# The first tile's convolution moves from VectorE to TensorE in a Mamba-2 layer with a ternary FFN

## Chip, cores and metric

One Trainium2 chip, one core. The metric is the device time of one execution in microseconds (us); the median of the runs counts. The engines are TensorE (PE; its weight loads, PEld, have rows of their own), VectorE (DVE), ScalarE (ACT), GpSimd (POOL) and SyncE (SP), which issues the DMAs.

## What is computed

The input is u, 4 sequences of 1024 tokens with 512 features. A Mamba-2 mixer and a gated FFN with ternary weights follow each other, each with a residual and a layer norm. Cut to what matters here:

```python
zxbcdt = u @ W_in.T                      # z 1024, xBC 1280, dt 16 columns
xpad = jnp.pad(xBC, ((0, 0), (3, 0), (0, 0)))
xBC = sum(xpad[:, w:w + l, :] * conv_w[:, w] for w in range(4)) + conv_b
xBC = silu(xBC)                          # x 1024, B 128, C 128
...                                      # chunked state-space scan: y
y = rmsnorm(y * silu(z)) * norm_w @ W_out.T
x = layernorm(u + y)
up, gate = x @ ternary(W_up).T, x @ ternary(W_gate).T
out = layernorm(x + (silu(up) * gate) @ ternary(W_down).T)
```

The convolution runs along the tokens: each channel has four taps, and a token needs the three tokens ahead of it.

## The kernel before

The 4096 tokens are 8 tiles of 512 (t), and a tile is 4 chunks of 128 (c). Channels lie on the partitions, 128 at a time: xBC has 10 blocks (m), first B, then C, then x 0 to 7. Precision is kept by splitting fp32 operands into two fp16 parts, three products for each pair; a few products are true fp32.

A block of the mixer goes through these steps. `xp` (PE, L614): 12 matmuls 128x512 into a PSUM bank. `xp` (ACT, L1297 and L1302): a scaled copy into `pre`, which has two buffers and room for a halo of three tokens, and a second copy with the last tap and the bias into `acc`. `conv` (DVE): two copies of 3 columns carry the halo (L1015, L1017), and three SCALAR_TENSOR_TENSOR add the other taps to `acc` (L1019). `conv` (ACT, L1309): a Tanh. `silu` (DVE, L1034). `tr` (PE, L670; not for C): four transposes into a bank, and ACT copies them out (L1321). In tile 0 each `tr` is preceded by six small fp32 products that only keep PE busy (`keep_warm`, L607; the counts are in `WARM`).

Tile 0 shares its time with the preparation of the weights. ACT and DVE split W_in in 11 pieces and z in 4 (`inw`, L1241 and L904), W_out in 8 blocks (`outw`, L1263 and L934), and make the FFN's weights ternary (`ffw m i`: four sums of absolute values on ACT, L1273; one mean by way of PE, L624; four roundings on DVE, L949; four signs on ACT, L1280). A scale that needs a maximum or sum over all partitions goes DVE, PE (`ones` times a spread column, L624), DVE (L816 and the small lines behind it).

Behind the mixer comes the loop over chunks: `gate` (PE, 12 matmuls L614, for each half of z), `decay` (PE L719, ACT Exp L1361, DVE L1088), `y_state`, `new_state`, `y_chunk` (PE L730, L741, L751), `project` (PE L762), then the FFN of the tile before (PE L775, L788). PE, ACT, DVE, POOL and SP each run one queue strictly in order, and wait on semaphores.

The order of a queue is a sort. A list (`PLAN`) gives each step a due time, the running sum of PE costs in `LENGTH`; each engine adds its own lag from the tables `LAG` (and, for the steps of the start, `LAG0`) and sorts; steps of one kind keep their order. PSUM has two rings of four banks, `psM` and `psF`; a step takes the next bank of its ring in PE's order, and waits until that bank's holder of four takes ago is freed. So the first `gate` takes the bank that the last `tr` of the mixer held.

In tile 0 the queues end the mixer thus, before the change. PE: ... xp 7, xp 8, xp 9, tr 5, z sum, tr 6, dec, cs, tr 7, tr 8, tr 9, sum of ffw 0, sum of outw, cb, gate. ACT: ... conv 7, z piece, tr 5, tr 6, conv 8, cs, dec, z piece, ffw 0.0 to 0.2, conv 9, z piece, cs_split, z piece, tr 7, ffw 0.3, tr 8, three signs, outw (4 blocks), tr 9, sign, outw (4 blocks), ffw 1.0, gate.

Of the kernel before, what the change touches and what calls it, by code (L numbers as in the profile page):

```python
# [65 lines left out]
def build(nc, u, uT, W_inT, conv_w, conv_b, dt_bias, A_log, Dp, norm_w, W_outT, W_upT, W_gateT, W_downT, out):  # L66
# [26 lines left out]
    with ExitStack() as ctx:  # L93
# [301 lines left out]
        for c in range(NC):  # L395
# [15 lines left out]
            "DVE": dict(cb=0.4, cs=6.1, cs_split=6.8, dec=8.2, decay=-0.5, down=0.5, dt_first=-0.3,  # L411
                dt_second=6.4, ffn_last=0.7, gate=-0.5, new_state=0.4, project=2.1, scale_z=-8.1, silu=1.2,
                tr=6.3, turn_y=1.6, u_split=-0.8, up=2.7, xdt=-1.6, y_chunk=-3.2, y_state=-1.6),
            "ACT": dict(conv=1.9, cs=1.9, cs_split=2.5, dec=-6.8, decay=-0.4, dt_first=0.5, ffn_store=4.6,
# [11 lines left out]
                ffw2_round=-0.3, ffw2_round_5=-11.3, gate=2.6, gate_1=-0.4, gate_2=1.8, gate_3=0.4, inx=-0.1,
                inx_0=-0.5, inx_1=-0.8, inx_10=-14.2, inx_11=-1.2, inx_2=0.1, inx_6=0.4, inz=-0.5,
                new_state=5.7, new_state_2=-0.7, new_state_3=3.7, outw_0=-2.5, outw_2=-2.9, outw_6=-2.7,
                outw_7=0.1, project_0=1.3, project_2=1.5, project_3=0.5, res=16.8, rms=-0.5, scale_z=4.5,
                silu_0=-0.4, silu_1=2.9, silu_3=2.2, silu_4=2.6, silu_5=-1.3, silu_6=-1.0, skip=0.6, tr_0=-1.8,  # L430
                tr_1=5.0, tr_3=-1.1, tr_6=-2.3, tr_8=0.4, turn_x1=-0.1, u_scale=0.9, u_split=1.3, x1_norm_1=0.2,
                x1_norm_3=-5.0, xdt_0=-0.5, xp_3=-2.7, xp_7=3.4, xp_8=-0.1, xp_9=-10.4, xs=-0.7, y_chunk_0=0.6,
                y_chunk_1=-0.2, y_chunk_2=0.2, y_chunk_3=0.6, y_state=-2.0, y_state_0=5.9, y_state_1=0.1,
                y_state_3=5.4),
            "PE": dict(cb=0.7, cs=-1.0, dec=-1.1, decay=-0.8, ffw0_abs=6.3, ffw0_round=-0.3, ffw1_abs=-3.5,
                ffw1_round=4.3, ffw2_abs=8.8, ffw2_round=-1.3, gate=0.1, inx=12.3, new_state=-0.8, turn_x1=7.7,
                turn_y=24.3, u_scale=3.4, xw=1.0, y_chunk=-1.0, y_state=-2.7),
            "DVE": dict(cb=-0.1, conv=-1.7, cs=0.3, dec=0.6, decay=-1.7, dt_first=0.1, dt_second=-0.6,
                ffw0_abs=-1.3, ffw0_abs_1=0.7, ffw0_abs_2=-0.6, ffw0_abs_3=-8.8, ffw0_abs_4=2.4,
                ffw0_round_5=-6.5, ffw0_round_8=-4.8, ffw1_abs=-22.0, ffw1_abs_0=-0.6, ffw1_abs_1=4.5,  # L440
                ffw1_abs_2=1.0, ffw1_abs_3=-8.8, ffw1_abs_4=-18.0, ffw1_round=-0.2, ffw1_round_5=4.2,
                ffw1_round_6=1.1, ffw1_round_7=-3.2, ffw1_round_8=-1.6, ffw2_abs=4.7, ffw2_abs_0=0.9,
                ffw2_abs_1=-7.5, ffw2_abs_2=0.5, ffw2_abs_4=-3.1, ffw2_round=-1.7, ffw2_round_6=1.0,
                ffw2_round_7=-20.0, ffw2_round_8=6.0, gate=1.0, inx=1.4, inx_0=-0.2, inx_1=-1.8, inx_10=-7.0,
                inx_11=2.2, inx_2=-2.6, inx_3=-0.1, inx_5=0.1, inx_6=-2.8, inx_7=-21.4, inx_8=0.5, inx_9=2.7,
                inz=0.3, new_state=-0.5, outw_0=-1.5, outw_1=-1.4, outw_2=-0.7, outw_4=0.1, outw_6=2.0,
                scale_z=-5.1, silu=-0.2, tr=1.0, turn_x1=1.5, u_scale=2.4, xdt=-2.3, xw=2.5, y_chunk=0.7),
            "ACT": dict(conv=0.1, cs=-0.7, dec=-0.4, decay=-0.7, dt_first=-1.5, ffw0_abs=-0.1,
                ffw0_abs_1=3.1, ffw0_abs_2=-1.2, ffw0_abs_4=0.5, ffw0_round_6=-6.2, ffw0_round_7=-0.7,
                ffw0_round_8=0.1, ffw1_abs=0.2, ffw1_abs_1=-1.4, ffw1_abs_2=-3.6, ffw1_abs_4=-1.3,  # L450
                ffw1_round=-1.8, ffw1_round_7=-35.7, ffw1_round_8=0.9, ffw2_abs=3.7, ffw2_abs_0=-0.3,
                ffw2_abs_4=-4.5, ffw2_round=2.4, ffw2_round_5=-1.3, ffw2_round_6=4.5, ffw2_round_7=5.7,
                ffw2_round_8=0.1, inx=1.8, inx_0=-2.4, inx_1=-5.2, inx_10=4.5, inx_11=25.4, inx_2=-0.6,
                inx_3=-0.6, inx_4=1.6, inx_6=1.1, inx_7=-23.9, inz=0.1, outw_0=-0.9, outw_1=-1.1, outw_2=-24.9,
                outw_4=-2.0, outw_5=0.5, outw_6=0.7, outw_7=-21.6, rms=-0.1, rms_scale=-0.5, tr=0.6,
                turn_y=-9.2, x1_norm=-0.3, xp=2.0),
            "POOL": dict(new_state=-9.1, project=14.0, rms=2.4, skip=2.8),
            "SP": dict(cs_split=-6.0, ffn_store=-0.6, ffw0_abs=-13.6, ffw0_round=3.4, ffw1_abs=-12.7,
                ffw1_round=-6.5, ffw2_abs=3.8, inx=-10.4, inz=23.3, load_uT=-2.6, outw=-11.6, res=-10.0,
                turn_x1=-3.0, turn_y=-4.7),  # L460
# [72 lines left out]
        for what, *a in order("PE"):  # L533
# [16 lines left out]
            elif what == "ffw":  # L550
                if a[1] == W_PIECES:
                    hold(psM, "wsum", sum_of["ffn", a[0]])
            elif what == "xp":
                hold(psM, "xp", *a)
            elif what == "tr":
                hold(psM, "tr", a[0], turned.index(a[1]))
            elif what == "dt_first":
                hold(psM, "dtp", a[0])
            elif what == "cs":
                hold(psM, "cs", a[0])  # L560
            elif what == "dec":
                hold(psM, "dec", a[0])
            elif what == "cb":
                hold(psM, "cb", k)
            elif what == "gate":
                hold(psM, "z", k, a[2])
            elif what == "decay":
                for r in range(4):
                    hold(psF, "dk", k, r)
            elif what == "y_state":  # L570
                hold(psM, "yo", k, 0)
                hold(psM, "yo", k, 1)
            elif what == "new_state":
                hold(psM, "ns", k, 0)
                hold(psM, "ns", k, 1)
            elif what == "y_chunk":
                hold(psM, "yc", k, a[2])
            elif what == "project":
                hold(psF if last and a[0] + 1 < NT else psM, "po", k)
            elif what == "up" and len(columns(*a)) == 1 or what == "up_part" and a[2] == 0:  # L580
                ring = psM if len(columns(*a[:2])) == 2 else psF
# [9 lines left out]
        def tensor_program():  # L591
# [60 lines left out]
            def xp(t, n):  # L652
# [150 lines left out]
        def vector_program():  # L803
# [201 lines left out]
            def conv(t, m):  # L1005
# [421 lines left out]
        def pool_program():  # L1427
# [236 lines left out]
```

## Time and profile before

| | |
|---|---|
| median of 3 runs | 1629.13 us (1626.23 to 1630.52) |
| the profiled execution | 1626.43 us, its span 1625.2 us |
| busy in the span | PE 1546.9 us (95%), DVE 1197.0 (74%), ACT 696.5 (43%), POOL 403.5 (25%) |
| the chain that ended last | PE 81%, DVE 12%, ACT 3% |

A span is what the profiler recorded between the first and the last instruction; the rest of the execution's time lies around it. A busy PE is one with a matmul under way; the granted clock says at what speed. Shares over the whole span are averages over stages with different limits, so a stage is read from its own windows.

### The profile page before, as it was taken

To read this page: it belongs to the slowest core of one execution; us is meant where nothing else is said; L and a number is where in the kernel's file an instruction comes from. 1 tells how busy PE (TensorE), PEld (TensorE's weight loads), DVE (VectorE), ACT (ScalarE), POOL (GpSimd) and SP (SyncE) were. 2 spreads that over 40 slices of the span, in tenths; PEclk is the share of its full clock that TensorE was granted. 3 is DMA by queue.
4 is the path that set the end of the run, shared out by engine and by line. 5 is a ranking of instruction groups with operands and counts; after the bars stand their busy time and mean duration, and the time that the engine had idled before them with its cause. 6 is when DMAs were issued, how large, how long until landed. Compare 5 with 4: busy or idle time off the path is not lost.

```text
span 1625.2 us, 21765 instructions
## 1 busy us (share of the span) xinstructions
PE 1546.9 (95%) x8114; PEld 812.0 (50%) x8114; DVE 1197.0 (74%) x2046; ACT 696.5 (43%) x1079; POOL 403.5 (25%) x415
## 2 busy tenths in 40 slices
PE   5769999999999999999999999999999999999998
PEld 2535554455445554455544555455454555445543
DVE  6988885878758786687867787587875778667555
ACT  5776653335423453334533254234533245333222
POOL 1025200451004500263001620045100550026201
PEclk9889999999999999999999999999999999999999
DMA  7135101122011210112010210112201121002200
GB/s 274 52 131 142 34 7 41 27 52 40 1 40 41 51 27 5 37 46 59 14 40 17 62 34 7 40 27 52 40 1 41 46 51 23 15 1 52 66 1 26
DMA packets 126984, 71.61 MB, mean 44 GB/s; under 512 B 108960, under 2 KB 109472, under 8 KB 125856
## 3 DMA queue, kind: packets, MB, share of 16 engines
q1 hardware_dynamic: 126880, 70.23, 16.4%
q8 instruction: 64, 1.05, 0.3%
q14 instruction: 40, 0.33, 0.1%
HBM read 36.26 MB, written 8.39 MB: 27 GB/s over the span
## 4 chain that ended last, share of the span: by engine, by line
PE 81%; DVE 12%; ACT 3%; issue 2%; SPq 1%; DMA 1%; POOL 0%; DVEq 0%; ACTq 0%; POOLq 0%
PE psF L775 24%; PE psM L614 20%; PE psF L788 12%; PE psM L762 8%; PE psM L751 7%; PE psM L741 2%; PE psF L762 2%; PE psM L730 2%; PE psM L670 2%; PE psF L719 1%; DVE work L1088 1%; DVE work L1133 1%; DVE work L1171 1%; DVE work L1165 1%; ACT hid L1396 1%
## 5 line engine op out<-in xcount | busy, mean ns | idle before, releaser
L775 PE MATMUL psF<-x1T,Wup 128*128 128x512 f16 (+2 forms) x1040 | 238.9, 372 | 4.2 <-DVE work L1165 2.7
L775 PE MATMUL psF<-x1T,Wgate 128*128 128x512 f16 (+2 forms) x1040 | 238.8, 372 | 0.0
L788 PE MATMUL psF<-Wdown,hid 128*128 128x512 fp8e4 x1024 | 228.7, 379 | 0.8 <-DVE hid L1175 0.8
L614 PE MATMUL psM<-uTs,Win 128*128 128x512 f16 x960 | 217.7, 382 | 7.9 <-DVE Win L904 4.2
L1175 DVE TENSOR_TENSOR hid<-work,hid 128x512 f16<-128x512 f32 x128 | 98.1, 766 | 136.8 <-ACT hid L1396 136.8
L1469 POOL TENSOR_TENSOR work<-xtok,dts 128x1024 f32<-128x1024 f32 x28 | 53.4, 1907 | 584.9 <-ACT xtok L1321 584.9
L614 PE MATMUL psM<-Win,uTs 128*128 128x512 f16 (+1 forms) x1152 | 191.9, 314 | 4.8 <-ACT xtok L1321 4.8
L1019 DVE SCALAR_TENSOR_TENSOR work<-work,cw 128x512 f32<-128x512 f32 x240 | 179.8, 749 | 5.7
L1405 ACT ACTIVATE work<-psF,wsc 128x512 f32<-128x512 f32 x126 | 86.6, 688 | 208.6 <-PE psF L775 207.7
L775 PEld LDWEIGHTS psF<-x1T,Wgate 128*128 128x128 fp8e4 x1040 | 100.6, 98 | 117.2
L788 PEld LDWEIGHTS psF<-Wdown,hid 128*128 128x128 f16 x1024 | 99.6, 98 | 118.2 <-DVE hid L1175 4.1
L775 PEld LDWEIGHTS psF<-x1T,Wup 128*128 128x128 fp8e4 x1040 | 100.5, 98 | 112.9 <-DVE work L1165 3.2
L614 PEld LDWEIGHTS psM<-uTs,Win 128*128 128x128 f16 x960 | 93.6, 98 | 118.4 <-issue 12.9
L614 PEld LDWEIGHTS psM<-Win,uTs 128*128 128x128 f16 x1152 | 87.2, 99 | 94.2 <-issue 11.7
L762 PE MATMUL psM<-Wout,work 128*128 128x512 f16 x600 | 133.6, 379 | 0.0
L1508 POOL TENSOR_SCALAR st<-st 128x1 f32<-128x1 f32 x64 | 37.4, 585 | 377.5 <-DVE st L1138 376.4
L751 PEld LDWEIGHTS psM<-work 128*128 128x128 f32 x1024 | 119.7, 192 | 16.0 <-issue 12.6
L1396 ACT ACTIVATE hid<-work 128x512 f16<-128x512 f32 x128 | 80.1, 626 | 100.7 <-DVE work L1171 100.4
L751 PE MATMUL psM<-work 128*128 128x64 f32 x1024 | 118.7, 273 | 1.6 <-DVE work L1088 1.6
L1369 ACT ACTIVATE work<-work 128x1024 f16<-128x1024 f32 x32 | 33.8, 1056 | 191.6 <-DVE work L1126 191.6
L1191 DVE SCALAR_TENSOR_TENSOR x<-psF,wsc,x 128x512 f32<-128x512 f32 x64 | 47.9, 749 | 84.3 <-PE psF L788 84.3
L1133 DVE SCALAR_TENSOR_TENSOR work<-work,st 128x1024 f16<-128x1024 f32 x32 | 55.5, 1735 | 61.9 <-ACT work L1376 61.9
(201 smaller groups left out, 2262.4 us busy)
## 6 DMA issues: line engine op xcount, KB each, us to landing
uTf<-in_uT SPq DMA_DIRECT2D x8, 1024.0 KB, 5.6
res<-in_u SPq DMA_DIRECT2D x32, 256.0 KB, 3.2
out_y<-x SPq DMA_DIRECT2D x32, 256.0 KB, 2.4
hid<-in_W_inT SPq DMA_DIRECT2D x4, 512.0 KB, 8.3
work<-in_W_inT SPq DMA_DIRECT2D x1, 2048.0 KB, 9.5
hid<-in_W_upT SPq DMA_DIRECT2D x2, 1024.0 KB, 5.7
hid<-in_W_gateT SPq DMA_DIRECT2D x2, 1024.0 KB, 6.4
hid<-in_W_downT SPq DMA_DIRECT2D x2, 1024.0 KB, 6.6
```

What stands on the lines that cost most here:

```text
L614: i = mm(bank, w if channels_out else x, x if channels_out else w, start=(kd == 0 and wi == ui), stop=(kd == KD - 1 and wi == 1))
L751: i = mm(bank[:, (h - w * HW) * HD:(h - w * HW + 1) * HD], Lm[:, h, :], xdt[:, h * HD:(h + 1) * HD], start=True, stop=True)
L762: i = mm(bank[:, :], yT[:, yi * XT + x, :], Wout[:, wi, x, :], start=(x == 0 and yi == wi), stop=(x == XT - 1 and yi == 1))
L775: ins = mm(bank[:, a:b], Wm[:, kd, e * P:(e + 1) * P], x1T[:, i, kd, a:b], start=(kd == 0 and i == 0), stop=(kd == KD - 1 and i == 1))
L788: ins = mm(bank[:, :], hid[:, i, n, c * P:(c + 1) * P], Wdown[:, h * EH + n, :], start=(n == 0 and i == 0), stop=(n == EH - 1 and i == 1))
L1019: ins = v.scalar_tensor_tensor(acc[:, r, :], pre[:, s, 1 + tap:1 + tap + T], cw[:, ct, tap:tap + 1], acc[:, r, :], ALU.mult, ALU.add)
L1133: v.scalar_tensor_tensor(lo, y, st[:, t % 2, c, 1:2], hi, ALU.mult, ALU.subtract).then_inc(sem["y_lo"], 1)
L1175: v.tensor_tensor(hid[:, 1, e % EH, :], fh[:, b, :], hid[:, 0, e % EH, :], ALU.subtract).then_inc(sem["hid_lo"], 1)
L1191: v.scalar_tensor_tensor(x1[:, c, :], bank_of["dn", t, h, c][:, :], FS, x1[:, c, :], ALU.mult, ALU.add).then_inc(sem["ff_sum"], 1)
L1396: act(hid[:, 0, e % EH, :], fh[:, e % 2, :], ACT.Copy).then_inc(sem["hid_hi"], 1)
L1405: act(fth[:, e % 2, :], bank_of["up", t, e][:, :], ACT.Tanh, scale=UP_T).then_inc(sem["ff_tanh"], 1)
L1469: g.tensor_tensor(heads(xs, H), heads(xtok[:, c, :], H), dts[:, 8, ch].unsqueeze(2).broadcast_to([P, H, HD]), ALU.mult).then_inc(sem["xs_d ...
```

## The change

For tile 0, DVE's three products of a block go. POOL gets a step `conv`: four products of the identity with a tap's column, 128x128, written into `S` (free until the first state; two sets of four). PE gets a step `conv`: four fp32 products of such a diagonal with `pre` shifted by the tap, summed in a bank of `psF`. ACT no longer makes its second copy from the `xp` bank; it makes one from the new bank with the bias, ahead of the Tanh. The new semaphore `taps` takes the place of `conv` for tile 0, `diags` says that diagonals are there. The other tiles are as before.

```diff
+        def diag(m, tap):
+            n = m % 2 * TAPS + tap
+            return S[:, n * P:(n + 1) * P]
...
+        def conv_done(t, n):
+            if t == 0 or t == 1 and n <= 0:
+                return sem["taps"], n + CT * t
+            return sem["conv"], n + CT * (t - 1)
...
-        WARM = {'wsum': 0, 'tr': 6, 'y_state': 0, 'new_state': 0, 'y_chunk': 11, 'turn_y': 24, 'turn_x1': 1}
+        WARM = {'wsum': 0, 'tr': 0, 'y_state': 2, 'new_state': 0, 'y_chunk': 10, 'turn_y': 23, 'turn_x1': 9}
...
+            "cv": lambda t, m: ("conv_tanh", m + 1),
...
+            elif what == "conv":
+                if a[0] == 0:
+                    hold(psF, "cv", *a)
...
+            def conv(t, m):                                   # PE
+                if t:
+                    return
+                pe.wait_ge(sem["diags"], m + 1)
+                pe.wait_ge(sem["xp_out"], 2 * m + 2)
+                pe.wait_ge(sem["halo_new"], m + 1)
+                bank = take("cv", t, m)
+                for tap in range(TAPS):
+                    i = mm(bank[:, :], diag(m, tap), pre[:, m % 2, 1 + tap:1 + tap + T], start=(tap == 0),
+                           stop=(tap == HALO))
+                i.then_inc(sem["taps"], 1)
...
             def conv(t, m):                                   # DVE
-                ve.wait_ge(sem["conv"], g + m - 1)
+                ve.wait_ge(*conv_done(t, m - 1))
...
                 v.tensor_copy(halo[:, ct, :], pre[:, s, 1 + T:1 + T + HALO]).then_inc(sem["halo_new"], 1)
+                if t == 0:
+                    return
                 for tap in range(HALO - 1, -1, -1):
...
             def xp(t, n):                                     # ACT
-                se.wait_ge(sem["conv"], g + n - 1)
+                se.wait_ge(*conv_done(t, n - 1))
...
+                act(pre[:, n % 2, 1 + HALO:1 + HALO + T], bank[:, :], ACT.Copy,
+                    scale=comb if ct >= XT else comb_x(t)).then_inc(sem["xp_out"], 2 if t == 0 else 1)
+                if t == 0:
+                    return
...
             def conv(t, m):                                   # ACT
+                se.wait_ge(*conv_done(t, m + 1))
+                if t == 0:
...
+                    act(acc[:, m % 4, :], bank[:, :], ACT.Identity, bias=cb[:, ct:ct + 1])
+                    act(tnh[:, m % 2, :], bank[:, :], ACT.Tanh, bias=cb[:, ct:ct + 1]).then_inc(sem["conv_tanh"], 1)
+                    return
...
+            def conv(t, m):                                   # POOL
+                if t:
+                    return
+                po.wait_ge(sem["small_done"], 1)
+                po.wait_ge(sem["taps"], m - 1)
+                for tap in range(TAPS):
+                    i = g.tensor_scalar(diag(m, tap), ident[:, :], cw[:, block[m], tap:tap + 1], None, ALU.mult)
+                i.then_inc(sem["diags"], 1)
```

(The notes behind a `#` name the engine and are added here.) The lags are set anew: nearly all of `LAG0`, and of `LAG` two numbers (`dec` on DVE 8.2 to 7.6, `cs` on ACT 1.9 to 1.7). Sorted by due time and lag, the queues of tile 0 read, after the change:

- PE: setup, xp 0, x sum, xp 1, xp 2, xp 3, conv 0, conv 1, conv 2, tr 0, xp 4, conv 3, xp 5, tr 2, xp 6, conv 4, tr 3, conv 5, conv 6, dt_first, tr 4, xp 7, xp 8, xp 9, conv 7, tr 5, z sum, tr 6, conv 8, cs, dec, conv 9, tr 7, tr 8, tr 9, sum of ffw 0, sum of outw, cb, gate; from there on the order is that of before.
- ACT: ... xp 9, conv 7, tr 5, z piece, tr 6, conv 8, cs, dec, ffw 0.0 to 0.2, z piece, conv 9, cs_split, tr 7, z piece, z piece, ffw 0.3, tr 8, three signs, outw (4 blocks), tr 9, outw (4 blocks), ffw 1.0, gate, with the fourth sign (ffw 0.8) behind the gate.
- DVE: ... conv 7, dt_second, silu 6, z scale, conv 8, silu 7, conv 9, z piece, silu 8, cs, outw.1, z piece, silu 9, dec, cs_split, z piece, z piece, roundings of ffw 0, ... outw.6, cb, xdt, decay, gate, gate, y_chunk (first half), outw.7, new_state, y_chunk (second half). Before, outw.7 stood ahead of cb, and new_state behind both halves.
- POOL: conv 0, the memset of the halo, conv 1 to conv 9, then as before, with xs of chunk 1 ahead of rms of chunk 0, and project of chunk 0 ahead of new_state of chunk 2.
- SP: cs_split (12 DMAs) ahead of the loads of the second FFN matrix; turn_y of chunk 0 ahead of the loads res 0 and 1; some loads of the third matrix one place later or earlier.
- In tiles 1 to 7 `dec` moves one place ahead of a `silu` on DVE.

## Rows read from the trace of the kernel before

**Rows 1.** Windows: stretch, its length, busy (x count) by engine, PE clock, DMA, GB/s.
```profile
40.00:60.00 20.00, 18.58 (x157) 12.65 (x156) 18.70 (x47) 14.52 (x27) 0.00 (x0) 1.00 0.25 95
60.00:80.00 20.00, 12.32 (x86) 10.89 (x85) 18.87 (x33) 18.07 (x24) 0.00 (x0) 0.82 0.03 11
80.00:100.00 20.00, 8.38 (x29) 4.09 (x30) 15.36 (x28) 15.29 (x16) 3.90 (x2) 0.58 0.61 220
100.00:120.00 20.00, 17.54 (x101) 11.29 (x98) 19.01 (x25) 13.66 (x21) 7.44 (x5) 1.00 0.19 47
...
220.00:260.00 40.00, 40.00 (x202) 20.15 (x201) 28.98 (x55) 15.55 (x27) 0.00 (x0) 1.00 0.01 2
```

**Rows 2.** Chain that ended last, in time, around the first gate: start, us, what.
```profile
92.95 0.49 ACT xtok L1321
93.57 4.33 PE psM L614 x12
```

**Rows 3.** Groups by line in 0 to 330 us (tiles 0 and 1): L1019.
```profile
L1019 DVE SCALAR_TENSOR_TENSOR work<-work,cw 128x512 f32<-128x512 f32 x60 | 45.0, 749 | 1.4
```

**Rows 4.** The same chain: PE's steps at full clock.
```profile
22.21 2.59 PE psM L614 x12
...
150.29 1.77 PE psM L741 x4
...
180.20 1.72 PE psM L741 x4
...
206.87 0.44 PE psM L670 x4
...
223.83 0.61 PE psM L696 x6
...
227.90 0.89 PE psM L688 x8
```

**Rows 5.** Timeline of PE: start, us, instruction, count: dt_first.
```profile
47.84 1.35 PE L614 MATMUL psM<-Win,uTs 128*128 128x16 f16 x48
```

**Rows 6.** Timeline of ACT in the mixer's tail: weight sum, Tanh, z piece, sign, Wout.
```profile
67.33 1.91 ACT L1273 ACTIVATE Wup<-fst 128x2048 fp8e4<-128x2048 f32 x1
...
73.01 0.62 ACT L1309 ACTIVATE work<-work 128x512 f32<-128x512 f32 x1
...
75.09 1.14 ACT L1241 ACTIVATE Win<-work,wsc 128x1024 f16<-128x1024 f32 x1
...
84.71 2.00 ACT L1280 ACTIVATE Wup<-fst,wsc 128x2048 fp8e4<-128x2048 f32 x1 [5.62 <-DVE fst L949]
...
90.40 2.54 ACT L1263 ACTIVATE Wout<-x,nw 128x512 f16<-128x512 f32 x4
```

**Rows 7.** Timeline of DVE there: last silu, ffw sum, rounding, out scale, Wout.
```profile
76.44 0.68 DVE L1034 SCALAR_TENSOR_TENSOR work<-work 128x512 f32<-128x512 f32 x1
...
81.26 0.15 DVE L941 TENSOR_REDUCE wsc<-wsc 128x1 f32<-128x4 f32 x1
...
83.39 1.29 DVE L949 TENSOR_SCALAR fst<-fst,wsc 128x2048 f32<-128x2048 f32 x1
...
89.37 0.23 DVE L928 TENSOR_SCALAR nw<-nw,wsc 128x8 f32<-128x8 f32 x1
...
95.97 4.14 DVE L934 SCALAR_TENSOR_TENSOR Wout<-x1T,nw,Wout 128x512 f16<-128x512 f32 x4 [2.01 <-ACT Wout L1263]
```

**Rows 8.** Timeline of POOL: a 128x128 select, a product, the slowest small TENSOR_SCALAR.
```profile
1.23 0.30 POOL L1437 TENSOR_SCALAR_AFFINE_SELECT ident<-ones 128x128 f32<-128x128 f32 x1
...
110.91 1.90 POOL L1469 TENSOR_TENSOR work<-xtok,dts 128x1024 f32<-128x1024 f32 x1
...
141.27 1.09 POOL L1508 TENSOR_SCALAR st<-st 128x1 f32<-128x1 f32 x1
```

**Rows 9.** Timeline of DVE: one product of 128x128, alone and beside POOL.
```profile
8.68 0.29 DVE L841 TENSOR_SCALAR spread<-ident,sc 128x128 f32<-128x128 f32 x1
...
111.07 1.82 DVE L841 TENSOR_SCALAR spread<-ident,sc 128x128 f32<-128x128 f32 x1
```

More of the change, by code:

```diff
@@ L426, in build @@
[L426 to L460, printed above, removed]
+                conv_6=-2.4, cs=0.8, decay_0=-0.1, decay_1=0.1, decay_2=2.2, dt_first=2.4, dt_second=1.9,
+                ffn_store=-2.0, ffw0_abs_1=-28.9, ffw0_abs_4=0.7, ffw0_round_6=-2.6, ffw1_abs=1.2,
@@ new lines, in build @@
+            "ACT": dict(conv=0.1, cs=-1.1, dec=-0.4, decay=-0.7, dt_first=1.3, ffw0_abs=-0.1,
+                ffw0_abs_0=0.2, ffw0_abs_1=3.1, ffw0_abs_2=-3.2, ffw0_abs_4=-6.1, ffw0_round_6=-6.3,
+                ffw0_round_7=-1.8, ffw0_round_8=5.8, ffw1_abs=0.2, ffw1_abs_1=-1.4, ffw1_abs_2=-3.0,
+                ffw1_abs_3=1.1, ffw1_abs_4=-0.8, ffw1_round=-1.6, ffw1_round_6=0.4, ffw1_round_7=-35.7,
+                ffw2_abs=4.3, ffw2_abs_0=-0.3, ffw2_abs_3=0.3, ffw2_abs_4=-16.8, ffw2_round=2.4,
+                ffw2_round_5=-1.3, ffw2_round_6=4.5, ffw2_round_7=8.5, ffw2_round_8=0.1, inx=1.8, inx_0=-1.3,
+                inx_1=-6.7, inx_10=4.5, inx_11=25.4, inx_2=-0.6, inx_3=-0.6, inx_4=1.2, inx_6=1.1, inx_7=-24.3,
+                inz=0.6, outw_0=-1.5, outw_1=-1.1, outw_2=-24.9, outw_4=-2.1, outw_5=0.5, outw_7=-24.1,
+                rms=-0.1, rms_scale=-0.5, tr=0.6, turn_y=-12.0, x1_norm=-0.3, xp=2.0),
@@ L461, in build @@
+            "POOL": dict(conv=-7.9, new_state=-5.6, project=9.5, rms=4.0, skip=1.6, xs=-4.0),
+            "SP": dict(cs_split=-4.4, ffn_store=-0.6, ffw0_abs=-9.0, ffw0_round=1.9, ffw1_round=0.9,
+                ffw2_abs=-7.9, inx=-4.5, inz=41.5, load_uT=-2.6, outw=-13.5, tr=-1.7, turn_x1=-5.9,
+                turn_y=-4.7),
         }
-        WARM = {'wsum': 0, 'tr': 6, 'y_state': 0, 'new_state': 0, 'y_chunk': 11, 'turn_y': 24, 'turn_x1': 1}
+        WARM = {'wsum': 0, 'tr': 0, 'y_state': 2, 'new_state': 0, 'y_chunk': 10, 'turn_y': 23, 'turn_x1': 9}
@@ L793, in ffn_last @@
                 down(t, 1, c)
-            does = dict(setup=setup, xw=xw, inw=inw, outw=outw, ffw=ffw, u_scale=u_scale, xp=xp, tr=tr, dt_first=dt_first,
+            does = dict(setup=setup, xw=xw, inw=inw, outw=outw, ffw=ffw, u_scale=u_scale, xp=xp, conv=conv, tr=tr, dt_first=dt_first,
                         cs=cs_, dec=dec_, cb=cb_, gate=gate, decay=decay, y_state=y_state, new_state=new_state, y_chunk=y_chunk,
@@ L1518, in ffn_last @@
                 row_scale(t, c, "out_mv", "out_nm")
-            does = dict(setup=setup, fresh=fresh, xs=xs_,
+            does = dict(setup=setup, conv=conv, fresh=fresh, xs=xs_,
                         new_state=new_state, skip=skip, rms=rms, project=project_out, ffn_last=ffn_last)
```

45 lines of the change are left out of this document (35 added, 10 removed).

## Prediction, made before the changed kernel was run

> **What bounds the kernel now.** I read the windows first, for where TensorE (PE) is not full. From 220 us on it is busy 40.0 of 40 us, and the first 100 us are where it idles: 7.7 us of 60 to 80 and 11.6 us of 80 to 100, at a mean granted clock of 0.82 and 0.58 of full speed [rows 1]. There VectorE (DVE) is the full engine, 18.7 to 19.0 of 20 us in three of the four windows shown up to 120 us [rows 1]. A change to tile 0's mixer can therefore act on one date only: when the first gate matmul of chunk 0 starts, at 93.57 us. Behind it comes a chunk loop in which DVE is full (19.0 of 20 us), and behind that PE is. The chain of waits says what releases that gate: not DVE but ScalarE (ACT), whose copy of the last transpose (L1321, 92.95) frees the PSUM bank [rows 2]. The 30 convolution instructions that go are 749 ns each [rows 3]: 30 x 0.749 = 22.5 us of DVE. The question is whether the gate gets those 22.5 us.
>
> **PE's queue before that gate.** Durations at full clock, from the chain: a projection (xp, 12 matmuls) 2.59 us; two fp32 products 128x128 by 128x512 (four records, new weights for each product) 1.72 us in one piece and 1.77 in another, so 0.86 to 0.89 each; a transpose step 0.44; cs 0.89 and dec 0.61 [rows 4]; dt_first 1.35 less its overlap, 1.2 [rows 5]. A convolution of one block is four fp32 products: 3.44 us, and ten of them 34.4 us. No row shows four of them summed into one bank with weights that GpSimd wrote, so I bound them by these two pieces, 34.4 to 35.4 us, and take the piece without a wait in it, 34.4.
>
> The first projection on the new queue that matters starts at 22.21 [rows 4]. From there to the end of conv 9, PE must do, in its own order: 9 xp, 23.3; 10 conv, 34.4; six transposes, 2.6; dt_first, 1.2; cs and dec, 1.5; one z sum, 0.25. Sum 63.3, so 85.5 at the earliest. Walking the waits adds little: ACT's xp(n) waits for conv n-2 (two buffers in pre), but PE has another step meanwhile. The one stall is conv 8: its halo copy stands on DVE behind the z scale, and that waits for PE's z sum; from the sum to the copy DVE needs seven small instructions, some 1.7 us, of which PE has 0.44 of work to do: 1.3 to 1.4 us. Without cs, dec and conv 9 the sum is 58.3, so conv 8 ends at 22.2 + 58.3 + 1.4 = 82.0, and conv 9 at 82.0 + 1.5 + 3.4 = 87.0. The keep-warm products of the transposes (54 calls) go; PE idled beside them, so they give nothing.
>
> **The tail, which is not moved forward.** In ACT's new order, conv 8 is followed by cs, dec, three weight sums (ffw 0.0 to 0.2), one z piece, and only then conv 9. By rows: 82.0 + Identity and Tanh 1.2 (a Tanh of 512 columns is 0.62, less the overlap) + 0.5 + 0.3 + three sums 5.7 (67.33 to 73.01) + a z piece 1.04 gives 90.7 (0.5 is a copy of 512 columns, 0.49 [rows 2], and dec is shorter); conv 9 there takes 1.2: 91.9 [rows 6]. DVE's last silu then ends at 92.6; before it ended at 77.1 [rows 7]. Next on ACT: cs_split 0.5, transpose copy 0.5, two z pieces 2.1, the fourth weight sum 2.0: 97.0. DVE waits for that sum; from the reduction to the first rounding it took 2.13 us (81.26 to 83.39), so 99.2; one rounding 1.2: 100.4 [rows 7]. ACT then signs three pieces, 5.7 us (84.71 to 90.40), 106.1, scales four Wout blocks, 2.46 us (90.40 to 92.86), and only then copies the last transpose: 109.1 [rows 6]. The out scale, 6.2 us behind the first rounding (83.39 to 89.6) [rows 7], is ready at 105.4, in time. So the gate starts at 109.2 against 93.57: **+15.6 us**. It starts cold again, since PE is idle ahead of it; its 4.33 us stays [rows 2].
>
> **Behind the gate.** DVE's order puts outw.7 (two Wout blocks, half of 4.14 us [rows 7]) and the two copies into S between the halves of y_chunk; this queue is full there, so I add 1 us (bounds 0 and 2.1: the copies come earlier than before). One keep-warm call less per y_chunk is a quarter of a product, 0.22 us [rows 4]; two more per y_state, hidden behind PE's wait for S. Net +0.5 to +1. ffw 0.8 on ACT moves behind the gate, 2 us off ACT, hidden. SP's moves are free: the 12 DMAs of cs_split now stand before the next weight load, which waits for the first sign anyway; turn_y stands ahead of two res loads, which are wanted a whole projection later. POOL's xs of chunk 1 moves ahead of rms 0; its product waits for the new state and ends about when rms can start. In later tiles dec moves one place ahead of a silu on DVE, which is not full there. Nothing behind the gate gives the delay back: DVE sets the loop up to about 170 us, then PE, and both only shift.
>
> **The builds on GpSimd.** The 40 builds are 128x128 products by a column. No row shows that form: an affine_select of 128x128 took 0.30 us; the slowest small TENSOR_SCALAR 1.09 us [rows 8]. Four take 1.2 to 4.4 us. Build m starts when conv m-2 ends, so it has conv m-1's 3.44 us to itself at least; at 0.30 it is hidden, at 1.09 it costs 1 us at conv 2 and at conv 6 each. I take 0.30, the nearest form. DVE: a 128x128 product that took 0.29 us alone took 1.82 us while GpSimd ran a product [rows 8, 9]. The Trainium skill ("SBUF — State Buffer", Who interferes with whom) speaks against the change here: a DVE instruction in a two-port mode and a GpSimd instruction exclude each other for the whole instruction, and the trace agrees. What it takes here is on DVE, which now waits for PE; only the first two builds, beside the DVE chain of 18 to 24 us, can cost PE up to 1 us.
>
> **Sum**, against the profiled execution (1626.4 us, 2.7 below the median of the three, 1629.1): 1626.4 + 15.6 + 0.7 = 1642.7. I say 1643. A measurement here tells about 0.3%, 5 us, from no change.
>
> **Rivals.**
> (a) Faster: DVE was the limit, it loses 22.5 us, and the tail slips under PE's convolutions. Then PE's own queue sets the gate: conv 9 at 87.0, three transposes 1.3, two sums and cb 0.7: 89.0, 4.6 earlier, and warm, 1.7 us less: 1620. The Trainium skill ("Perfetto Trace Analysis", Optimizing Scalar/DVE Operations) says offloading may make sense if DVE is saturated; by that rule this is the case. For it: DVE at 18.9 of 20 us [rows 1]. Against it: between conv 9 and the last transpose copy ACT's queue holds 13.8 us of work. It decides from the point where that copy ends before 93 us. Chance 0.05.
> (b) Half the tail overlaps: DVE and the weight sums are never waited for. Floor: conv 9 on PE at 87.0, ACT's own conv 9 and 13.8 us, the copy: 102.5, so +9: 1635. Chance 0.14.
> (c) Absorbed: as (b), and the loop behind gains back the few us that DVE idles in it (1.0 of 100 to 120 [rows 1], some 4 over four such stretches) and as much on PE: 1627 to 1631. For it: keep-warm calls are slack on PE. Against: DVE's queue is the limit there. Chance 0.05.
> (d) Builds and DVE exclude each other so often that diagonals come late: ten blocks at 1 to 2 us more on top of the forecast: 1653 to 1660. Chance 0.06.
> The forecast keeps 0.70. The change cannot fail to do what it says: tile 0 returns before the DVE products and the new PE step has no other source.
>
> **Numbers.** The range takes (b), the forecast with its bounds (0 to 1 for the products, 0 to 3 for the builds, 0 to 2.1 for outw.7, a run 1 us below to 2.7 us above the profiled one): 1633 to 1651; left out are (a), (c), most of (d). Faster by over 0.3%: (a), 0.05. Within: (c), 0.05. Slower: 0.90.
>
> **What would show it.** Right: PE nearly full from 22 to 87 us with conv steps of 3.44 us; no L1019 before tile 1; DVE idle in 24 to 90, waiting for PE and ACT; the last silu at about 92, the first gate at about 109, released by L1321; the first full PE window some 16 us later; the rest of the trace unchanged. Wrong: a gate before 95 us, ACT finding its weight sums done before conv 8, a product pitch other than 0.86, or TENSOR_SCALAR builds over 0.9 us.

## The result, and the profile after

The changed kernel takes 1649.42 us (median of 4 runs, 1647.08 to 1651.63), the kernel before 1628.05 (4 runs): ratio 1.0129, 95% interval 1.0116 to 1.0142. It is slower, by 21.4 us; the forecast was 1643. The profiled execution has a span of 1647.0 us (device time 1648.3 against 1626.4 before).

The windows of the changed kernel, columns as in [rows 1]:

```profile
20.00:40.00 20.00, 19.10 (x66) 8.53 (x65) 6.66 (x21) 7.27 (x12) 9.24 (x15) 1.00 0.81 319
40.00:60.00 20.00, 19.94 (x74) 9.43 (x73) 9.39 (x19) 9.90 (x18) 7.51 (x12) 1.00 0.01 1
60.00:80.00 20.00, 19.09 (x119) 9.98 (x118) 9.74 (x39) 12.36 (x22) 7.26 (x12) 1.00 0.28 106
80.00:100.00 20.00, 9.81 (x41) 5.79 (x39) 12.81 (x19) 15.64 (x21) 0.00 (x0) 0.79 0.01 1
100.00:120.00 20.00, 11.85 (x62) 7.38 (x63) 17.61 (x26) 18.70 (x22) 4.35 (x2) 0.70 0.45 160
120.00:140.00 20.00, 14.24 (x73) 8.48 (x73) 17.39 (x23) 10.71 (x15) 7.67 (x6) 0.99 0.40 105
```

PE and DVE have changed places. From 20 to 80 us PE, not DVE, is the full engine: 19.1 to 19.9 of 20 us, at the full granted clock, while DVE, before at 17.7 from 20 to 40 us and at 18.7 and 18.9 behind that [rows 1], falls to under 10. From 80 us on PE idles for 24 us up to 140; before, it idled for 19 us between 60 and 100 [rows 1]. The chain of waits tells why (start, us, what):

```profile
30.11 10.30 PE psF L686 x24
...
52.79 3.44 PE psF L686 x8
...
78.42 3.69 PE psF L686 x8
...
84.16 2.98 ACT Wup L1304 x3
...
92.54 0.49 ACT xtok L1365
...
99.17 1.30 DVE fst L978
...
102.40 3.07 ACT Wup L1311 x2
...
108.72 0.49 ACT xtok L1365
...
109.35 4.11 PE psM L630 x12
```

L686 is the convolution on PE; eight records make a block. It is the path up to 82.1 us. From there the path leaves PE and runs down ACT's queue: weight sums (L1304), rounding on DVE (L978), signs (L1311), the copy of the last transpose (L1365). The first gate (L630) starts at 109.35 us against 93.57 [rows 2], released by the same copy as before. From conv 9 on, the timeline of all engines reads (the columns of [rows 6], and what ended the idle time before it in brackets):

```profile
83.43 3.65 PE L686 MATMUL psF<-work,S 128*128 128x512 f32 x8
...
90.75 0.70 ACT L1350 ACTIVATE work<-psF,cb 128x512 f32<-128x512 f32 x1
...
92.10 0.68 DVE L1065 SCALAR_TENSOR_TENSOR work<-work 128x512 f32<-128x512 f32 x1
...
100.49 2.00 ACT L1311 ACTIVATE Wup<-fst,wsc 128x2048 fp8e4<-128x2048 f32 x1 [3.01 <-DVE fst L978]
...
106.18 2.54 ACT L1294 ACTIVATE Wout<-x,nw 128x512 f16<-128x512 f32 x4
...
109.85 4.49 DVE L963 SCALAR_TENSOR_TENSOR Wout<-x1T,nw,Wout 128x512 f16<-128x512 f32 x2
...
130.82 1.90 POOL L1540 TENSOR_TENSOR S<-S,dec 128x1024 f32<-128x1024 f32 x1 [1.16 <-PE psM L759]
130.88 2.93 DVE L1164 SCALAR_TENSOR_TENSOR work<-work,st 128x1024 f16<-128x1024 f32 x1 [1.40 <-ACT work L1420]
...
138.45 1.28 DVE L1129 TENSOR_TENSOR work<-psM,dec 128x512 f32<-128x512 f32 x2
139.18 4.12 PE L623 MATMUL psM<-ident,ones 128*128 128x128 f32 x20 [2.14 <-DVE work L1129]
```

The last four lines are the chunk loop. The y_chunks of the four chunks start at 118.98, 143.15, 165.36 and 189.86 us against 103.64, 124.80, 146.54 and 171.33 before, which is 15.3, 18.4, 18.8 and 18.5 us later, and the projection of chunk 3 at 211.2 against 192.1: +19.1. That stays +19.1 at the same projection of tiles 1, 2 and 3 and becomes +21.9 at that of tile 4, then +21.6. So the 21.9 us of this execution are 15.8 up to the gate, 3.3 in the loop behind it, and 2.8 far behind.

The builds, as a group by line (columns of [rows 3]):

```profile
L1507 POOL TENSOR_SCALAR S<-ident,cw 128x128 f32<-128x128 f32 x40 | 25.6, 659 | 45.1 <-PE psF L686 34.8 <-DVE cb L912 10.3
```

659 ns each, twice what the forecast took, and within its bounds.

### The profile page after: what moved, and what is told of

Read it like the earlier page. It is cut to its first block, busy times and chain, and to the rows that moved or that the text cites. A ratio compares the mean times of both kernels' runs of the same rounds, so it can differ in the third digit from the quotient of the medians.

```text
span 1647.0 us, 21751 instructions
## 1 busy us (share of the span) xinstructions
PE 1569.8 (95%) x8090; PEld 815.7 (50%) x8090; DVE 1178.7 (72%) x2016; ACT 696.9 (42%) x1079; POOL 427.1 (26%) x455
## 4 chain that ended last, share of the span: by engine, by line
PE 82%; DVE 9%; ACT 4%; issue 2%; SPq 1%; DMA 1%; POOL 1%; DVEq 0%; ACTq 0%; POOLq 0%
PE psF L804 24%; PE psM L630 20%; PE psF L817 12%; PE psM L791 7%; PE psM L780 6%; PE psM L770 2%; PE psF L791 2%; PE psM L759 2%; PE psF L686 2%; PE psM L699 2%; PE psF L748 1%; DVE work L1202 1%; DVE work L1196 1%; ACT hid L1440 1%; DVE work L1164 1%
## 5 line engine op out<-in xcount | busy, mean ns | idle before, releaser
L630 PE MATMUL psM<-uTs,Win 128*128 128x512 f16 x960 | 217.2, 381 | 4.6 <-DVE Win L933 4.2
L630 PE MATMUL psM<-Win,uTs 128*128 128x512 f16 (+1 forms) x1152 | 193.3, 316 | 9.1 <-ACT xtok L1365 4.8
L1050 DVE SCALAR_TENSOR_TENSOR work<-work,cw 128x512 f32<-128x512 f32 x210 | 157.3, 749 | 4.9
L804 PEld LDWEIGHTS psF<-x1T,Wup 128*128 128x128 fp8e4 x1040 | 100.4, 98 | 114.1 <-DVE work L1196 3.1
L630 PEld LDWEIGHTS psM<-uTs,Win 128*128 128x128 f16 x960 | 93.6, 98 | 114.8 <-issue 8.5
L630 PEld LDWEIGHTS psM<-Win,uTs 128*128 128x128 f16 x1152 | 87.3, 99 | 100.6 <-issue 13.8
```

What stands on the lines that cost most here:

```text
L630: i = mm(bank, w if channels_out else x, x if channels_out else w, start=(kd == 0 and wi == ui), stop=(kd == KD - 1 and wi == 1))
L804: ins = mm(bank[:, a:b], Wm[:, kd, e * P:(e + 1) * P], x1T[:, i, kd, a:b], start=(kd == 0 and i == 0), stop=(kd == KD - 1 and i == 1))
L1050: ins = v.scalar_tensor_tensor(acc[:, r, :], pre[:, s, 1 + tap:1 + tap + T], cw[:, ct, tap:tap + 1], acc[:, r, :], ALU.mult, ALU.add)
```

## The experiments

They were timed in three groups, each on one chip beside the kernel before, and each ratio is to that. Its median was 1627.24 us (7 runs, 1626.15 to 1628.96) beside the two products, the tail moved forward, the old order and the new order alone; 1627.68 (19 runs, 1626.16 to 1630.87) beside the swaps undone, the single diagonal and the first two splits; and 1627.56 (23 runs, 1626.34 to 1630.97) beside the others.

**What sets the gate: PE's products, or the tail behind them?** First, two of the four products of each block left out (taps 1 and 2 of tile 0 are not computed):

```diff
-                for tap in range(TAPS):
+                for tap in (0, HALO):
                     i = mm(bank[:, :], diag(m, tap),
```

> The changed kernel with taps 1 and 2 of tile 0's convolution left out on TensorE (two products a block in place of four; the diagonals are still built). T: TensorE has 17.2 us less to do, conv 9 ends at 71 to 76 us in place of 86.9, the first gate at 92 to 99, 1632 to 1639. Rival H (the hand-offs of a block between TensorE, ScalarE and VectorE set the pace, not the products): conv 9 moves by less than 6 us, gate not before 103, over 1643.

1638.22 us, ratio 1.0060 (1.0043 to 1.0077). Conv 9 and gate in PE's timeline:

```profile
70.15 1.94 PE L686 MATMUL psF<-work,S 128*128 128x512 f32 x4
...
96.06 4.79 PE L630 MATMUL psM<-Win,uTs 128*128 128x512 f16 x12 [4.77 <-ACT xtok L1365]
```

20 products of 0.86 us less are 17.2 us; conv 9 ends 15 us and the gate starts 13.3 us earlier. PE's products are on the path. Then all products kept, and steps of ACT, DVE and PE moved forward by hand (here four of them):

```diff
+        MOVES = {"ACT": [(("ffw", 0, 0), ("conv", 0, 4)), (("ffw", 0, 1), ("conv", 0, 4)),
+                         (("ffw", 0, 2), ("xp", 0, 9)), (("ffw", 0, 3), ("xp", 0, 9)),
...
```

> The changed kernel with the tail moved forward: ScalarE's four weight sums of the first FFN matrix and two z pieces ahead of conv 8, two signs ahead of conv 9, the last transpose copies ahead of the other signs and Wout blocks; VectorE's W_out sum, z pieces and two roundings ahead of the last silu. T with its second half (the tail behind the mixer, not the products alone, delays the gate): conv 9 still ends at 86 to 89 us, the gate starts at 93 to 99, 1633 to 1641. If the products alone delay it: gate not before 105, 1645 or more.

1639.89 us, ratio 1.0073 (1.0058 to 1.0088):

```profile
83.89 3.65 PE L696 MATMUL psF<-work,S 128*128 128x512 f32 x8
...
92.96 2.92 DVE L988 TENSOR_SCALAR hid<-hid,wsc 128x2048 f32<-128x2048 f32 x1
...
95.99 1.74 DVE L851 TENSOR_SCALAR spread<-ident,wsc 128x128 f32<-128x128 f32 x1
...
97.87 0.76 PE L650 MATMUL psM<-spread,ones 128*128 128x128 f32 x2 [7.07 <-DVE spread L851]
...
98.85 5.33 PE L640 MATMUL psM<-Win,uTs 128*128 128x512 f16 x12
```

Conv 9 ends within 0.5 us of where it did, the gate is 10.5 us earlier. So both parts of the path are shown: PE sets when the tail can start, and the order of the tail sets the rest. Even so the gate is 5.3 us later than before. PE's queue does not do that: PE is through with the last transpose at 90.8 and then idles 7.07 us, until DVE has the operand of W_out's sum; the gate now follows that sum. Two of DVE's instructions in that time run beside GpSimd's first products: a rounding takes 2.92 us in place of 1.28, and a 128x128 product 1.74 in place of 0.29 [rows 9].

**Are the order and the keep-warm products free?** The forecast said that the keep-warm calls at the transposes give nothing and that most moves are hidden. The changed kernel with `LAG`, `LAG0` and `WARM` of before:

```diff
-        WARM = {'wsum': 0, 'tr': 0, 'y_state': 2, 'new_state': 0, 'y_chunk': 10, 'turn_y': 23, 'turn_x1': 9}
+        WARM = {'wsum': 0, 'tr': 6, 'y_state': 0, 'new_state': 0, 'y_chunk': 11, 'turn_y': 24, 'turn_x1': 1}
...
```

> The change with the lags and keep-warm counts of before: the convolution of tile 0 on TensorE, but every queue in its old order (the six keep-warm products ahead of each transpose are back). Theory T (TensorE's 34.4 us of products make the mixer longer, and the tail of ScalarE and VectorE work follows it unmoved): conv 9 ends at 87 to 92 us, the first gate at 107 to 112, and the loop behind it takes as long as before, without the 3 us that the swapped order there costs: 1642 to 1648. Rival O (the new queue orders cost the time, the convolution itself gains): within 5 us of before, or faster.

1654.14 us, ratio 1.0160 (1.0145 to 1.0175). Both theories missed: the old order is slower still.

```profile
91.48 3.60 PE L685 MATMUL psF<-work,S 128*128 128x512 f32 x8
...
118.34 5.28 PE L629 MATMUL psM<-Win,uTs 128*128 128x512 f16 x12 [4.77 <-ACT xtok L1364]
```

Conv 9 ends 8 us later. PE is full up to there (20.00 of 20 us from 40 to 60 and from 60 to 80), and six groups of keep-warm products, 1.5 us each, stand in its queue ahead of conv 9. The old order came back with them, so the 8 us are not shown to be theirs alone. The loop, though, is as long as in the kernel before: 68.2 us from the first y_chunk to the fourth (129.79 to 198.03) against 67.7 (103.64 to 171.33); in the changed kernel it is 70.9. Now the reverse, the kernel before, its convolution on DVE, with the three tables of after, without and with the keep-warm calls at the transposes (`'tr': 0`, then `'tr': 6`):

> The kernel before with the new lags and keep-warm counts, the convolution still on VectorE. T: VectorE's mixer stays as it was, first gate at 92 to 97 us, and only the swaps behind the gate show: 2 to 6 us over before, 1630 to 1634. O: 15 to 21 us over before.

> The run with the kernel before in the new order, with the 54 keep-warm calls of the transposes put back. That run lost 5 us up to the gate (98.73) and 6 behind it, with TensorE at a mean granted clock of 0.83 in its mixer. Theory (the missing keep-warm products did it, the order is worth little): gate at 92 to 95, clock near 1.0 from 20 to 60 us, time 1627 to 1632. Rival (the order itself costs): gate at 97 or later, 1636 or more.

1639.72 us (1.0072, 1.0057 to 1.0087) without and 1638.27 (1.0060, 1.0047 to 1.0073) with them. The first fell between its two expectations; for the second the theory missed and the rival held (its gate but for 0.01 us). Windows and gates, first without:

```profile
40.00:60.00 20.00, 12.55 (x95) 6.95 (x94) 15.81 (x32) 13.06 (x25) 0.00 (x0) 0.74 0.07 22
60.00:80.00 20.00, 10.97 (x56) 7.20 (x53) 17.17 (x41) 14.27 (x20) 0.00 (x0) 0.74 0.20 85
...
98.73 5.17 PE L615 MATMUL psM<-Win,uTs 128*128 128x512 f16 x12 [4.77 <-ACT xtok L1322]
```

and with them:

```profile
40.00:60.00 20.00, 15.80 (x132) 10.85 (x131) 16.39 (x35) 13.69 (x24) 0.00 (x0) 0.91 0.10 34
60.00:80.00 20.00, 14.89 (x107) 12.37 (x105) 18.28 (x43) 14.87 (x21) 0.00 (x0) 0.92 0.17 73
...
96.99 4.57 PE L615 MATMUL psM<-Win,uTs 128*128 128x512 f16 x12 [4.78 <-ACT xtok L1322]
```

The keep-warm calls are worth a granted clock of 0.91 against 0.74 and 1.7 us at the gate of a kernel whose PE idles. With them, the new order alone still costs 3.4 us at the gate (96.99 against 93.57), and its loop takes 70.9 us from the first y_chunk to the fourth (107.09 to 177.96). So the loop is 67.7 and 68.2 us long in the old order and 70.9 and 70.9 in the new one, with the convolution on DVE and on PE: its 3.2 us come with the three tables, whoever makes the convolution. The other runs agree, with 68.2 to 69.6 by the old tables and 70.9 to 72.6 by the new ones, where no step behind the gate was moved by hand. The tables hold the loop's keep-warm counts too; no run changes those without the order.

**Which part of the order costs behind the gate?** From the first gate to the second y_chunk it is 31.23 us in the kernel before and 33.80 in the changed one. The three swaps of the forecast undone:

```diff
+        MOVES = {"DVE": [(("outw", 7), ("cb", 0, 0)), (("new_state", 0, 0), ("turn_y", 0, 0))],
+                 "POOL": [(("rms", 0, 0), ("xs", 0, 1))]}
```

> The changed kernel with the order behind the first gate put back: DVE makes outw.7 and the two S copies of chunk 0 where the kernel before has them, and POOL makes rms 0 ahead of xs of chunk 1. Theory (the swaps cost what arises between the first and the second y_chunk, 118.98 to 143.15 against 103.64 to 124.80): gate unchanged at 108.5 to 110, second y_chunk at 139.5 to 141.5, time 2 to 4 us under the changed kernel, 1645 to 1648. Rival (the cold spell of TensorE there does it, whatever the order): second y_chunk at 142.5 to 143.5, time within 1 us of the changed kernel.

1650.31 us, ratio 1.0136 (1.0121 to 1.0151), distance 34.58, loop 72.0 (120.52 to 192.49). My theory fell: the swaps by themselves are not the cause. Its rival, TensorE's half clock, held in the time and missed in the second y_chunk (144.18). The timeline showed outw.5 to 7 on DVE at 5.82 us, beside GpSimd's product, where the kernel before takes 4.14 behind it [rows 7]. What keeps DVE back there is ScalarE's ffw 0.8, which the new order puts behind the gate. So that was put back as well:

```diff
+                 "ACT": [(("ffw", 0, 8), ("outw", 5))],
```

> The changed kernel with the swaps behind the gate undone, and ScalarE's ffw 0.8 also put back ahead of its last Wout blocks, so that VectorE's outw.5 to 7 wait for them as in the kernel before and no longer run beside GpSimd's product (5.82 us there against 4.14). Theory (what is lost behind the gate is VectorE and GpSimd holding each other up, and TensorE's half clock that follows): first gate at 109 to 110, its distance to the second y_chunk 31 to 32 us (kernel before 31.23, changed kernel 33.80, swaps undone 34.58), time 1645.5 to 1648. Rival (the distance is set by something else that the change brought): 33.5 us or more, 1649 or more.

1649.57 us, ratio 1.0132 (1.0119 to 1.0145). The distance is 32.19, just outside the theory's 31 to 32, and the loop 69.9 us (119.15 to 189.05): 1.0 of its 3.2 us is given back, 2.1 against the run with the swaps alone. In the time nothing is seen of it; the theory's time missed. Of the rest, the timeline shows one collision more. In this run (GpSimd, then DVE):

```profile
131.73 1.90 POOL L1550 TENSOR_TENSOR S<-S,dec 128x1024 f32<-128x1024 f32 x1 [1.54 <-PE psM L769]
131.77 2.94 DVE L1120 TENSOR_TENSOR work<-xtok,dts 128x1024 f32<-128x1024 f32 x1
```

and in the kernel before:

```profile
116.26 1.22 DVE L1079 TENSOR_TENSOR work<-xtok,dts 128x1024 f32<-128x1024 f32 x1
116.28 2.96 POOL L1486 TENSOR_TENSOR S<-S,dec 128x1024 f32<-128x1024 f32 x1 [1.60 <-PE psM L730]
...
121.51 1.28 DVE L1098 TENSOR_TENSOR work<-psM,dec 128x512 f32<-128x512 f32 x2
```

The first two are the same two instructions as in that run; whichever starts second is held up, DVE by 1.7 us, GpSimd by 1.1. Before, DVE was first by 0.02 us; here it is second by 0.04. DVE is the engine that the loop waits for.

What follows on PE, in windows of the keep-warm products of chunk 1, in the changed kernel:

```profile
139.20:143.20 4.00, 4.00 (x21) 4.00 (x22) 3.90 (x7) 0.38 (x1) 2.50 (x2) 0.57 0.07 25
```

and in the kernel before:

```profile
122.20:124.90 2.70, 2.66 (x24) 2.66 (x24) 2.60 (x6) 0.00 (x0) 2.50 (x2) 1.00 0.00 0
```

The granted clock is 0.57 there, most of the time at the lower of the two levels, where it is 1.00 before: the 20 records take 4.12 us (139.18), where the kernel before has 22 in 2.72.

This splits what the changed kernel loses between its first two y_chunks, which lie 24.17 us apart against 21.16. DVE is through with the product ahead of the keep-warm group (L1129; L1098 before) at 139.73 and at 122.79, which is 20.75 and 19.15 us behind the first y_chunk; from there to the second y_chunk it is 3.42 and 2.01. So of the 3.0 us, 1.6 are DVE's, and 1.4 are those of the keep-warm products at the lower clock. That clock is not the new order's alone: the run with three blocks moved, below, has the old tables, takes 4.34 us for its 22 records there, and has a loop of 69.6 us.

**Are the builds hidden?** From block 2 on only tap 0 was built (the products of the other taps used stale diagonals):

```diff
-                for tap in range(TAPS):
+                for tap in range(TAPS if m < 2 else 1):
                     i = g.tensor_scalar(diag(m, tap),
```

> The changed kernel in which GpSimd builds one diagonal per block instead of four from block 2 on, so the products of the other taps use stale diagonals (their values are left out, their time is not). 24 of 40 builds of 0.66 us go. Theory (builds hidden): conv 9 still ends at 86 to 87, gate at 108.5 to 110, time within 1 us of the changed kernel, 1648 to 1651. Rival (diagonals come late, or GpSimd slows VectorE in the mixer): gate under 107 and time under 1647.

1648.12 us, ratio 1.0126 (1.0111 to 1.0141), in PE's timeline:

```profile
83.24 3.65 PE L686 MATMUL psF<-work,S 128*128 128x512 f32 x8
...
109.15 4.54 PE L630 MATMUL psM<-Win,uTs 128*128 128x512 f16 x12 [4.77 <-ACT xtok L1365]
```

0.2 us at the gate for 24 builds less: hidden.

**Does any share of the convolution pay on PE?** The tables of the kernel before, and only the last blocks on PE, where it has room [rows 1]; ACT's weight sums moved into its gaps. First blocks 7, 8, 9, then 5 as well:

```diff
+        BY_PE = [7, 8, 9]
...
+                if t or m not in BY_PE:
                     return
```

> Order and keep-warm of the kernel before, the convolution of the last three blocks only (7, 8, 9) on TensorE, the first seven on VectorE, and the first four weight sums of ScalarE moved into its gaps ahead of conv 9. VectorE loses 3 x 2.32 = 7.0 us, TensorE gains 10.3 us where the kernel before leaves it 7.7 us of 20 idle. Theory (what costs is that the blocks lie on TensorE's path, and that the tail stays behind them): where TensorE has room the move pays, gate at 86 to 92 against 93.57, time 1620 to 1626 against 1627. Rival (any block on TensorE costs, by its waits or its diagonals): gate at 95 or later, 1629 or more.

> As the run with three blocks, with block 5 on TensorE too (5, 7, 8, 9), and the weight sums a little further forward. VectorE loses 9.3 us. Block 5 lies where TensorE is busy 18.6 of 20 us in the kernel before. Theory: the fourth block gives VectorE 2.3 us more and costs TensorE 3.4 us where it has 1.4 us: gate within 2 us of the run with three blocks, 85 to 92, time 1619 to 1626. Rival: as above, gate at 95 or later, 1629 or more.

1629.23 us (1.0008, 0.9996 to 1.0020), gate at 96.48, and 1632.07 (1.0022, 1.0012 to 1.0031), gate at 94.94. Neither theory's gate or time came; the rival held, the second gate but for 0.06 us. DVE had stood 5.68 us before PE's z sum, queued behind the last projection and conv 7, and 2.89 us before the last Tanh, behind ACT's weight sums. So these were moved, with a control that has the same moves of ACT and DVE and no block on PE:

> The run with blocks 7, 8, 9 on TensorE, with what it waited for moved: TensorE's z sum ahead of conv 7 (VectorE waited 5.68 us for it), a third weight sum of ScalarE ahead of the last projection, the first roundings of VectorE directly behind the last silu, and ScalarE's copy of the last transpose ahead of its signs. Theory (7 us of VectorE are worth something once nothing waits for the tail): gate at 84 to 91, time 1618 to 1625. Rival (VectorE's loop behind the gate or the half clock takes it back): gate as early, but 1626 or more.

> Control: the kernel before, its convolution wholly on VectorE, with the same moves of ScalarE and VectorE (and TensorE's weight maximum) as the run with three blocks moved. Theory (the three blocks on TensorE bring the gain): 1625 to 1630, 3 to 7 us over that run. Rival (the moves alone bring it): within 2 us of that run.

1630.69 us (1.0017, 1.0007 to 1.0027) with the three blocks and 1631.03 (1.0014, 1.0004 to 1.0024) without. The theory missed; of the first rival only the time held, and the control's held, within 2 us of each other. Windows and gates, with the blocks:

```profile
60.00:80.00 20.00, 20.00 (x119) 14.71 (x117) 12.61 (x23) 14.59 (x22) 2.34 (x4) 1.00 0.03 11
...
71.10 0.69 DVE L1080 SCALAR_TENSOR_TENSOR work<-work 128x512 f32<-128x512 f32 x1 [4.10 <-ACT work L1366]
...
81.19 2.38 DVE L1096 SCALAR_TENSOR_TENSOR cs_from<-work,minus 48x512 f16<-48x512 f16 x1
...
91.64 4.93 PE L645 MATMUL psM<-Win,uTs 128*128 128x512 f16 x12
```

and without:

```profile
60.00:80.00 20.00, 11.01 (x81) 10.07 (x80) 17.98 (x35) 13.80 (x20) 0.00 (x0) 0.88 0.02 9
...
91.66 4.66 PE L624 MATMUL psM<-Win,uTs 128*128 128x512 f16 x12
```

The gates stand on the same date. DVE gives up 5.4 us of work in that window and waits instead, 4.1 us of it in one piece, for ACT's Tanh of a block that PE has just made; its last silu starts at 76.23 against 76.37. PE is full there, 20.00 of 20 us, five keep-warm groups of 1.5 us among it. Two of these stand ahead of the products that DVE waits for in that piece; a split without them was not run. Behind the last silu both runs are alike: the gate follows the sum of W_out, whose operand DVE makes at 90.22 and 90.24, and in both DVE is held up by GpSimd's first products, which start at 81.12 and 82.63, as the last copy of ACT was moved ahead (L1096 above takes 2.38 us in place of 0.75). In both the first y_chunk starts at 103.48 and 103.49 us, where the kernel before has 103.64: a gate 1.9 us earlier is worth nothing, as DVE sets the loop. No version beat the kernel before.

## Why the forecast was nearly right

**PE's queue: right.** A conv step of 3.44 us was predicted and measured, so a product is 0.86. Conv 8 ends at 82.1 (forecast 82.0), conv 9 at 86.9 by the start of the step behind it (87.0). That the dates fit so closely is in part luck: the stall ahead of conv 8 was 0.91 us, not 1.3 to 1.4, and conv 3 and conv 8, with 3.67 and 3.69 us in place of 3.44, made up for it.

**The tail: right.** Conv 9 on ACT gives way to the next step at 91.9 (91.9), the last silu 92.10 to 92.78 (92.6), the first rounding at 99.17 (99.2), the signs from 100.49 (100.4), Wout from 106.18 (106.1), the gate at 109.35 (109.2). The two experiments on the path bear out both halves of the sum. It was 15.6 by forecast, 15.8 measured.

**Behind the gate: the step that missed.** The term was 0.7 us, with 0 and 2.1 as bounds for outw.7 and the S copies; the loop lost 3.2 between its first and its fourth y_chunk. The two kernels with the new tables and the two with the old show that it goes with these. But the swaps, on which the forecast put its term, gave nothing back when undone. Up to the first y_chunk nothing is lost (9.63 us from the gate, before 10.07); of the 3.0 us lost by the second, 1.6 are DVE's and 1.4 the lower clock's. On DVE's side the sentence that failed most visibly is that ffw 0.8 "moves behind the gate, 2 us off ACT, hidden": once it is off ACT, DVE's Wout blocks start two us earlier, beside GpSimd's product, and are held up; put back with the swaps, it returned 1.0 us. The other 2.2 us stay open in part: the collision of 1.7 us and the half clock behind it were seen, but no run took them away by themselves. The forecast weighed PE's keep-warm calls by their number (0.22 us gained), not by their clock.

**The range: in part luck.** 1649.42 lies within the stated 1633 to 1651, but the loop's 3.2 us lie outside the bounds of their term, and the 2.8 us far behind had no term. They fitted into the room left for the products (0 to 1) and the builds (0 to 3), which took none of it.

**"The keep-warm products give nothing": wrong as a reason, without effect on the sum.** In the kernel before, in the new order, they are worth 1.7 us; in the changed one PE is full, and with the old order six groups of 1.5 us stand on its path ahead of conv 9.

**The moves called free: not free by themselves.** Alone, the new order costs the kernel before 3.4 us at the gate. In the changed kernel that is no extra term, as the queues were walked in the new order.

**The builds: mis-sized, hidden.** 0.30 us taken, 0.66 measured: 0.86 in the first group of four, 0.59 to 0.66 in the others. Rival (d) is out: 24 builds less moved the gate by 0.2 us. (By its own terms its upper end is 1663, not 1660.)

**"The rest of the trace unchanged": right for three tiles.** From the projection of tile 0 to that of tile 3 the delay stays 19.1 us. The 2.8 us behind it arise in one tile: from the projection of tile 3 to that of tile 4 it is 193.6 us, before 190.8. In windows:

```profile
788.40:982.00 193.60, 190.02 (x977) 97.77 (x976) 144.31 (x247) 78.68 (x126) 49.66 (x49) 0.99 0.15 34
910.90:914.20 3.30, 3.30 (x9) 1.11 (x8) 3.27 (x7) 0.60 (x1) 2.18 (x3) 0.50 0.99 212
```

and in the kernel before:

```profile
769.30:960.20 190.90, 188.30 (x978) 97.39 (x977) 144.19 (x247) 78.54 (x126) 50.17 (x49) 1.00 0.14 34
```

In the changed kernel TensorE runs at the lower level from 910.9 to 914.2 us, behind 11 us of which it was busy 8.8; in the kernel before it keeps the higher one through the whole tile. It is busy 1.7 us longer for the same work: so much of the 2.8 is the clock's, and the other 1.1 are not explained. Other tiles show the same step: from tile 1 to tile 2 the kernel before takes 192.5 us with such a stretch at 506.4, and the control without a split 190.8 without one. The 23 times of the kernel before lie in three heaps, 1626.3 to 1627.6, 1629.0 to 1629.5 and 1630.6 to 1631.0, as such stretches would place them. So I take these 1.7 us for scatter of the executions; each trace shows one execution only, and it was not tested.

**The rivals.** (a), DVE as the limit whose relief pays, is out: relieved of 22.5 us, it idles. What the Trainium skill ("Perfetto Trace Analysis", Optimizing Scalar/DVE Operations) says of a saturated DVE is about handing work to ScalarE or GpSimd; here PE took it. (b) needed the tail to overlap; moved by hand, it came to a gate at 98.85, so (b) was within reach, but not in the order given. (c) asked the loop to give time back; it took some.

## What to carry to other kernels

An engine that is 94% full in a window is not thereby the one whose relief pays. Price the moved work on the engine that takes it (a tap costs 0.75 us on DVE and 0.86 on PE), walk that engine's queue to the date that matters, and then walk the queue of the engine behind it.

Where a step leaves one engine, ask whose start it was holding back. A delay that kept two engines apart can be worth having: put back, it took 2.1 us off the loop of the run with the swaps undone, though nothing of it was seen in the time.

Test a split with a control that has its moves but not the split: with and without three blocks on PE the gate stood at 91.64 and 91.66.

## What the hardware showed that I had not expected

A start of 0.02 to 0.06 us before or after the other decides which of DVE and GpSimd loses: DVE took 2.94 us for a 128x1024 product that takes 1.22, or GpSimd 2.96 for one that takes 1.90. The Trainium skill ("SBUF — State Buffer", Who interferes with whom) says that the order of issue, not the shape, decides which of the two blocks; these rows agree.

TensorE fell to the lower level as chunk 1's keep-warm products began in the changed kernel, where it had been busy 8.6 of the 13 us up to 139, and stayed at the higher one in the kernel before, where it had been busy 6.5 of the 11 us up to 122. So the clock there was not to be read from the idle time.

GpSimd's 128x128 product by a column took 0.59 to 0.66 us in all groups of four but the first, where its 128x128 affine_select took 0.30 [rows 8].
